# Half of a causal convolution moved from VectorE into the input products of a state-space block

### Which function is being tuned?

```python
xz = x @ in_proj_w.T
u, z = jnp.split(xz, 2, axis=-1)          # 256 channels each
u = jax.nn.silu(causal_dwconv(u, conv_w, conv_b))   # 4 taps per channel
x_dbl = u @ x_proj_w.T                    # 256 -> 8 + 16 + 16
dt, Bm, Cm = x_dbl[..., :8], x_dbl[..., 8:24], x_dbl[..., 24:]
delta = jax.nn.softplus(dt @ dt_proj_w.T + dt_proj_b)
A = -jnp.exp(A_log)
y = selective_scan(u, delta, A, Bm, Cm) + u * D
y = y * jax.nn.silu(z)
```

### What does the change do?

For half 0 the convolution becomes part of the product. GpSimd makes four weight matrices `taps[:, t, :]`, the input weights with each column scaled by the tap of its channel, from a new input `conv_rows` (the taps spread over 128 partitions, 256 KB, loaded at the start of the block). TensorE then accumulates four products in one bank, each with one of these weights and the tokens of xT shifted by t, where xT has three columns of zeros ahead. ScalarE reads the bank once, with Silu and the bias. Half 1 keeps the old way. The order within a chunk is now u half 1, the chunk's own two gates, and then u half 0.

```diff
-            raw = me.sb("raw", [P, NH2, CONV - 1 + TOK])
-            xT = me.sb("xT", [P, TOK])
+            raw = me.sb("raw", [P, CONV - 1 + TOK])
+            xT_padded = me.sb("xT", [P, CONV - 1 + TOK])
+            xT = xT_padded[:, CONV - 1:CONV - 1 + TOK]
+            conv_rows = me.sb("conv_rows", [P, CONV, P])
+            taps = me.sb("taps", [P, CONV, P])
...
         for s in range(NC + 1):
-            items += [("u", s, h) for h in range(NH2) if s < NC]
+            items += [("u", s, 1), ("gate", s, 0), ("gate", s, 1), ("u", s, 0)] if s < NC else []
             items += [("dt", 0, 0), ("dt", 0, 1)] if s == NC else []
             items += [("xd", s - 2, 0)] if s >= 2 else []
-            items += [("gate", s - 1, h) for h in range(NH2) if s >= 1]
...
-                if what == "u" or what == "gate":
-                    if h == 0:
+                if what == "u" and h == 0:
+                    pe.wait_ge(norm.copied, c + 1)
+                    if c == 0:
+                        pe.wait_ge(padded, 2)
+                        pe.wait_ge(taps_ready, CONV)
+                    for t in range(CONV):
+                        last = pe.matmul(bank(what, c, h), taps[:, t, :], xT_padded[:, c * CH + t:c * CH + t + CH],
+                                         start=t == 0, stop=t == CONV - 1)
+                    last.then_inc(made, 1)
+                elif what == "u" or what == "gate":
+                    if what == "u" or h == 0:
                         pe.wait_ge(norm.copied, c + 1)
...
                 elif what == "xd":
-                    pe.wait_ge(u_ready, NH2 * (c + 1))
+                    pe.wait_ge(u_ready, c + 1)
+                    pe.wait_ge(u_read, NH2 * c + 2)
...
                 if 2 <= s < NC + 2:
                     c = s - 2
-                    for h in range(NH2):
-                        act.wait_ge(conv, tap(c, CONV - 2, h))
-                        act.activation(u[:, h, chunk(c)], u[:, h, chunk(c)], ACT.Silu).then_inc(u_ready, 1)
+                    act.wait_ge(conv, tap(c, CONV - 2))
+                    act.activation(u[:, 1, chunk(c)], u[:, 1, chunk(c)], ACT.Silu).then_inc(u_ready, 1)
                 if s < NC:
                     norm.copy(act, s)
+                    act.wait_ge(made, product_made("u", s, 1))
+                    act.activation(raw[:, CONV - 1 + s * CH:CONV - 1 + (s + 1) * CH], bank("u", s, 1),
+                                   ACT.Copy).then_inc(u_read, 1)
                     for h in range(NH2):
-                        act.wait_ge(made, product_made("u", s, h))
-                        act.activation(raw[:, h, CONV - 1 + s * CH:CONV - 1 + (s + 1) * CH], bank("u", s, h),
-                                       ACT.Copy).then_inc(raw_copied, 1)
+                        act.wait_ge(made, product_made("gate", s, h))
+                        act.activation(gate[:, h, chunk(s)], bank("gate", s, h), ACT.Silu).then_inc(gate_ready, 1)
+                    act.wait_ge(made, product_made("u", s, 0))
+                    act.activation(u[:, 0, chunk(s)], bank("u", s, 0), ACT.Silu, bias=w["conv_b"][:, 0:1]).then_inc(u_read, 1)
                 if 2 <= s < NC + 1:
                     c = s - 2
                     act.wait_ge(made, product_made("xd", c))
                     act.activation(xd[:, chunk(c)], bank("xd", c), ACT.Copy).then_inc(xd_ready, 1)
-                if 1 <= s <= NC:
-                    c = s - 1
-                    for h in range(NH2):
-                        act.wait_ge(made, product_made("gate", c, h))
-                        act.activation(gate[:, h, chunk(c)], bank("gate", c, h), ACT.Silu).then_inc(gate_ready, 1)
...
+                    dve.wait_ge(u_read, NH2 * c + 1)
+                    dve.tensor_scalar(u[:, 1, chunk(c)], raw[:, CONV - 1 + c * CH:CONV - 1 + (c + 1) * CH],
+                                      w["conv_w"][:, 1, CONV - 1:CONV], w["conv_b"][:, 1:2],
+                                      ALU.mult, ALU.add).then_inc(own_tap, 1)
...
             norm.power(pool, 0)
+            pool.wait_ge(w.loaded, w.full)
+            pool.wait_ge(rows_loaded, 16)
+            for t in range(CONV):
+                pool.tensor_tensor(taps[:, t, :], w["in_T"][:, 0:P], conv_rows[:, t, :], ALU.mult).then_inc(taps_ready, 1)
...
+            sp.dma_start(conv_rows[:, :, :], conv_rows_dram).then_inc(rows_loaded, 16)
             start_loads(sp, loads)
```

More of the change, by code:

```diff
@@ L208, in keep_warm, with mamba @@
         pe.matmul(bank, g["ident"][:, :], columns, start=True, stop=True)
-def mamba(nc, g, w, tag, x, xn, finish, normed, loads=()):
+def mamba(nc, g, w, tag, x, xn, finish, normed, conv_rows_dram, loads=()):
     with ExitStack() as ctx:
@@ L225, in mamba, with mamba_state @@
             b_cols = mi.sb("b_cols", [P, NT, XDBL])
-            mamba_state(nc, g, w, tag + "st", x, xn, u, gate, delta, du_T, b_cols, bc_dram, neg_a, diag_d, normed, loads)
+            mamba_state(nc, g, w, tag + "st", x, xn, u, gate, delta, du_T, b_cols, bc_dram, neg_a, diag_d, normed, loads, conv_rows_dram)
         finish(gate)
-def mamba_state(nc, g, w, tag, x, xn, u, gate, delta, du_T, b_cols, bc_dram, neg_a, diag_d, normed, loads):
+def mamba_state(nc, g, w, tag, x, xn, u, gate, delta, du_T, b_cols, bc_dram, neg_a, diag_d, normed, loads, conv_rows_dram):
     with ExitStack() as ctx:
@@ L263, in mamba_state @@
         made = m.sem("made")
-        raw_copied = m.sem("raw_copied")
+        u_read = m.sem("u_read")
         padded = m.sem("padded")
@@ L272, in mamba_state @@
         du_ready = [m.sem(f"du_ready{c}") for c in range(NC)]
+        rows_loaded = m.sem("rows_loaded")
+        taps_ready = m.sem("taps_ready")
         a_exp = m.sem("a_exp")
@@ L310, in mamba_state @@
         du_banks = [2, 4, 6, 4]
-        reader = {"u": raw_copied, "xd": xd_ready, "dt": delta_ready, "gate": gate_ready}
+        reader = {"u": u_read, "xd": xd_ready, "dt": delta_ready, "gate": gate_ready}
         def at_bank(b):
@@ L324, in reads, with tap @@
         def reads(what, c, h):
+            if what == "u":
+                return NH2 * c + NH2 - h
             return c + 1 if what == "xd" else NH2 * c + h + 1
-        def tap(c, k, h):
-            return NH2 * ((CONV - 1) * c + k) + h + 1
+        def tap(c, k):
+            return (CONV - 1) * c + k + 1
         def product_made(what, c, h=0):
@@ L367, in turn_b @@
                 if k == 0:
-                    pe.wait_ge(xd_ready, NC - 1)
-                else:
-                    pe.wait_ge(gate_ready, NH2 * (NC - 1) + 1)
+                    pe.wait_ge(u_read, NH2 * NC)
                 for c in range(NB * k, NB * (k + 1)):
@@ L396, in make @@
                 what, c, h = items[k]
-                if what == "u" and h == 0:
+                if what == "u" and h == 1:
                     norm.turn(pe, c)
@@ L557, in link @@
                 dve.wait_ge(chain, links[0])
-            dve.memset(raw[:, :, 0:CONV - 1], 0.0).then_inc(padded, 1)
+            dve.memset(raw[:, 0:CONV - 1], 0.0).then_inc(padded, 1)
+            dve.memset(xT_padded[:, 0:CONV - 1], 0.0).then_inc(padded, 1)
             dve.memset(carry[:, :, :], 0.0).then_inc(cleared, 1)
@@ L567, in _ @@
                 if s == 0:
-                    dve.wait_ge(padded, 1)
+                    dve.wait_ge(padded, 2)
                     dve.wait_ge(w.loaded, w.full)
@@ L575, in _ @@
                     c = s - 1
[L576 to L581, removed]
-                    for k in range(CONV - 1):
[L583 to L588, removed]
+                    dve.wait_ge(u_read, NH2 * c + 1)
+                    dve.tensor_scalar(u[:, 1, chunk(c)], raw[:, CONV - 1 + c * CH:CONV - 1 + (c + 1) * CH],
+                                      w["conv_w"][:, 1, CONV - 1:CONV], w["conv_b"][:, 1:2],
+                                      ALU.mult, ALU.add).then_inc(own_tap, 1)
+                    dve.wait_ge(own_tap, c + 1)
+                    for k in range(CONV - 1):
+                        if k:
+                            dve.wait_ge(conv, tap(c, k - 1))
+                        dve.scalar_tensor_tensor(u[:, 1, chunk(c)], raw[:, k + c * CH:k + (c + 1) * CH],
+                                                 w["conv_w"][:, 1, k:k + 1], u[:, 1, chunk(c)],
+                                                 ALU.mult, ALU.add).then_inc(conv, 1)
             def times_u(c):
@@ L634, in _ @@
             copy_b(0)
-            dve.wait_ge(conv, tap(NC - 1, CONV - 2, 1))
-            dve.wait_ge(own_tap, NH2 * NC)
+            dve.wait_ge(conv, tap(NC - 1, CONV - 2))
+            dve.wait_ge(own_tap, NC)
             times_u(0)
@@ L688, in _ @@
                     norm.power(pool, s + 1)
-            pool.wait_ge(conv, tap(NC - 1, CONV - 2, 1))
-            pool.wait_ge(own_tap, NH2 * NC)
+            pool.wait_ge(made, product_made("xd", NC - 2))
+            pool.wait_ge(conv, tap(NC - 1, CONV - 2))
+            pool.wait_ge(own_tap, NC)
             times_u(2)
```

(10 more changed lines are left out.)

### Where does the old version spend its time?

The page is one execution under the profiler, slowest core; times in us unless marked ns, Lnnn a source line. Parts: engine busy times, 40 slices in busy tenths (PEclk is TensorE's granted clock), DMA queues, the critical chain, the costliest instruction groups (busy, mean ns, idle before and its releaser), DMA issues. The chain is left out here.

```text
span 1941.8 us, 51028 instructions
## 1 busy us (share of the span) xinstructions
PE 1830.6 (94%) x19954; PEld 1020.5 (53%) x19954; DVE 1565.7 (81%) x3442; ACT 1212.7 (62%) x2417; POOL 524.6 (27%) x524
## 2 busy tenths in 40 slices
PE   6899988999999999999999988999889999999987
PEld 2555564444455555555444435555545555555554
DVE  6999965666899999996655569999669989899855
ACT  4797624122278888887422257986444888888855
POOL 0799910000200000004000007999430000000042
PEclk9999998999999999999999999999999999999999
DMA  5122200311312222222031111222021222232200
GB/s 169 63 99 90 87 1 7 87 49 33 116 26 52 52 52 52 52 39 41 1 88 49 38 46 65 97 89 88 1 78 54 54 53 56 55 56 56 32 23 23
DMA packets 58316, 110.29 MB, mean 57 GB/s; under 512 B 18935, under 2 KB 28676, under 8 KB 56668
## 3 DMA queue, kind: packets, MB, share of 16 engines
q1 hardware_dynamic: 57788, 106.51, 21.1%
q10 hardware_dynamic: 288, 0.52, 0.1%
HBM read 90.38 MB, written 16.22 MB: 55 GB/s over the span
## 5 line engine op out<-in xcount | busy, mean ns | idle before, releaser
L1841 ACT ACTIVATE a_probs<-a_ps_k 128x512 f32<-128x512 f32 (+3 forms) x1280 | 599.1, 545 | 211.1 <-PE a_ps_k L1740 131.0
L1905 DVE TENSOR_REDUCE a_maxes<-a_ps_q 128x1 f32<-128x512 f32 x768 | 504.4, 686 | 63.5 <-PE a_ps_q L1714 60.4
L1714 PE MATMUL a_ps_q<-a_k_op,a_q_op 84*32 84x512 bf16 (+7 forms) x5120 | 523.1, 349 | 10.8 <-DVE a_maxes L1902 7.3
L1736 PE MATMUL a_ps_k<-a_q_op,a_k_op 87*32 87x512 bf16 (+7 forms) x5120 | 508.8, 349 | 4.0 <-ACT a_probs L1841 3.4
L1758 PE MATMUL a_ps_o<-a_probs,a_vh 128*32 128x512 f32 (+3 forms) x2752 | 314.6, 503 | 0.8 <-ACT a_probs L1841 0.8
L1714 PEld LDWEIGHTS a_ps_q<-a_k_op,a_q_op 72*32 72x32 bf16 (+1 forms) x5120 | 185.6, 95 | 140.3 <-DVE a_maxes L1905 53.5
L1736 PEld LDWEIGHTS a_ps_k<-a_q_op,a_k_op 75*32 75x32 bf16 (+1 forms) x5120 | 182.8, 95 | 128.7 <-ACT a_probs L1841 77.4
L1902 DVE CUSTOM_DVE_ANT_0 a_ps_q<-a_ps_q,all_c_mask_q 128x128 f32<-128x128 f32 (+3 forms) x512 | 248.2, 496 | 1.5 <-PE a_ps_q L1714 0.5
L1153 ACT ACTIVATE e_silu<-e_psg,all_me_b 128x512 f32<-128x512 f32 x128 | 87.7, 687 | 227.7 <-PE e_psg L1085 227.7
L1236 DVE SCALAR_TENSOR_TENSOR e_mid<-e_psv,all_me_b,e_silu 128x512 f32<-128x512 f32 x128 | 95.7, 749 | 127.0 <-PE e_psv L1087 123.1
L1986 POOL CAST a_max_parts<-a_neg_max 128x16 bf16<-128x16 f32 x32 | 6.3, 197 | 700.1 <-DVE a_neg_max L1910 700.1
(11 more groups left out here) (308 smaller groups left out, 2977.8 us busy)
## 6 DMA issues: line engine op xcount, KB each, us to landing
e_w_rows<-e_comb SPq DMA_DIRECT2D x64, 256.0 KB, 3.2
a_q_op<-a_q_parts SPq DMA_DIRECT2D x30, 288.0 KB
a_k_op<-a_k_parts SPq DMA_DIRECT2D x30, 288.0 KB
m0st_c_rows<-m_c_rows SPq DMA_DIRECT2D x16, 512.0 KB
m0st_later<-m_c_rows SPq DMA_DIRECT2D x16, 512.0 KB
m1st_c_rows<-m_c_rows SPq DMA_DIRECT2D x16, 512.0 KB
m1st_later<-m_c_rows SPq DMA_DIRECT2D x16, 512.0 KB
a_outputs<-a_o_sb SPq DMA_DIRECT2D x448, 18.0 KB
```

What stands on the lines that cost most here:

```text
L1714: last = pe.matmul(ps_q[32 * r:32 * r + 32, use % QB, 0:width], q_op[h % SLOT][0:NR, part(t, r)], k_op[h % SLOT][0:NR, kc * CH:kc * CH + w ...
L1736: last = pe.matmul(ps_k[32 * r:32 * r + 32, b % KB, 0:width], k_op[h % SLOT][:, part(j, r)], q_op[h % SLOT][:, c * CH + first:c * CH + fir ...
L1841: act.activation(probs[:, n % PSLOT, 0:width], ps_k[:, b % KB, 0:width], ACT.Exp).then_inc(exp_done, 1)
L1905: dve.tensor_reduce(found, bank, AX.X, ALU.max).then_inc(q_read, 1)
```

### How long did it take before?

| what | value |
|---|---|
| median of three runs | 1947.58 us |
| the profiled execution, its own time | 1943.78 us |
| span of the profile | 1941.8 us |
| TensorE (PE) busy | 1830.6 us, 94% |
| VectorE (DVE) busy | 1565.7 us, 81% |
| ScalarE (ACT) busy | 1212.7 us, 62% |
| GpSimd (POOL) busy | 524.6 us, 27% |
| input stage of the first block | 10.5 to 47.2 us |
| input stage of the second block | 1127.4 to 1163.2 us |

### Did it help?

Slower: a run takes 0.73% more time than it did.

The changed kernel takes 1962.03 us (median of 4 runs, 1957.44 to 1965.8) against 1948.01 us before (median of 4, 1945.73 to 1950.1). The ratio is 1.0073 with a 95% interval of 1.0055 to 1.0091: slower by 14 us. The profiled execution took 1957.44 us.

What follows compares the result with a forecast made beforehand. VectorE paced the middle chunks before; the added TensorE products were taken to lie wholly on the input stages' path. Stretches of +4.7, +0.4, +2.8, +2.1 and -2.3 us gave +7.7 us a block, +15 us for two: 1962 us, range 1956 to 1967.

Steps and rivals of the forecast that it cites:

- VectorE's relief: Input stage: half the convolution leaves VectorE, half of 4.06 us of taps plus 0.5 us, about 2.5 us a chunk.
- The price of a product: Half 0 on TensorE: about 0.86 us each; three more cost 2.6 us a chunk, 10.3 us a block, 20.6 us in all.
- That all of it is on the path: Input stage: all added TensorE work lengthens it, as TensorE had only 5.4 us idle in 31.3 us of four stretches.
- the floor: Input stage: even if every TensorE hole filled, a block would end 5 us later.
- The stretches: Input stage, turn to turn: first chunk +4.7 us, second +0.4, later ones +2.8 and +2.1, last -2.3; +7.7 a block.
- That the second block behaves alike: Second block's input stage, at about 1127 us: behaves like the first, so +7.7 us a block gives +15 us for two.
- That the tail and the scan stay as they are: Behind xd, the input stage's last product: the tail and the scan keep their lengths.
- The way to the other side: Half 0's products: added passes cost half, holes close; 10.3 us less 10.8 us, 1947 us; within 0.2%: 0.04, faster: 0.03.
- The total: Whole run: +7.7 us a block, +15 us for two, 1962 us; slower: 0.93.

### Why was the prediction right?

The main cause of the outcome is the work added to TensorE: half of the convolution became three more f32 products per chunk, twelve per block, and each holds TensorE for 0.86 us. With these twelve products taken out of the changed kernel, and nothing else, the input stages fell by 10.6 us in each block (45.09 to 34.53 and 44.04 to 33.44 us), and the run to 1942.96 us, a ratio of 0.9968 (0.995 to 0.9985) to the kernel before. Twelve products of 0.86 us are 10.3 us, and the other 0.3 us lie in the first chunk, whose first three products took 5.16 us in the changed kernel and 4.88 us in this one. So with TensorE setting the pace the stage pays for all of them. The rest of the change, VectorE's relief among it, gives back only 2.2 and 2.5 us (36.76 to 34.53 and 35.93 to 33.44 us). The difference, +8.3 and +8.1 us, is what the two stages grew by. With the new order on both sides, a single product for half 0 against the convolution all on VectorE, the relief shortened the stages by 4.9 us (39.39 to 34.53), of which 1.8 us are a stretch of low clock, and by 2.2 us (35.63 to 33.44).

**The price of a product.** The prediction took 0.86 us from two products that showed as 1.88 us with the drain of the last. The four products of a chunk hold TensorE for 3.44 us, and with two of the four products left, and then with one, the stages lost 0.75 to 0.95 us for each product taken out. The Trainium skill, page "FP8 and Floating Point Precision", section "TensorE Precision Notes", says that true FP32 takes four passes through the array. The trace agrees: a chunk of 512 columns at the full 2.4 GHz, four times over, is 0.853 us.

**That all of it is on the path.** The prediction argued that TensorE had only 5.4 us of holes (idle time) in the last four of the five stretches of the first block's stage, a stretch being the time from one turn to the next, less than the 10.3 us added. That gives the direction and a floor, and both hold, but not that all 10.3 us are paid. In the same stretches after the change 3.6 us of holes are left (34.16 us long, 30.54 busy), so 1.8 us of the added work went into holes, and the stage grew by 8.3 us. The 10.3 us count all five stretches and the 5.4 us only four; with the 0.7 us of the first, the floor was 4.2 us and not the 5 us that it gave. VectorE's relief was sized as 2.5 us a chunk and measured as 2.2 us (5.06 to 2.87 us for its part of the convolution). Most of it could not be cashed, because once TensorE sets the pace VectorE's idle time is worth nothing: in the third chunk it is busy 2.81 of 9.84 us. What holds the last holes open is the copy of the turned tokens on ScalarE, for which TensorE waits 1.44 and 1.35 us in the third and fourth chunks.

**The stretches.** In the first block the prediction had +4.7, +0.4, +2.8, +2.1 and -2.3 us, in sum +7.7. Measured: +5.5, +0.4, +2.8, +2.1 and -2.4, in sum +8.4 us from the windows. The term that was too small is the first chunk, by 0.8 us. Of that, 0.46 us is something the prediction did not see: GpSimd makes the scaled weights while VectorE normalises, and the copy of the turned tokens starts at 12.17 instead of 11.71 us. The rest is the slow start: the first three products take 5.16 us, where two took 3.57 us before, so the third cost 1.6 us and not 0.86.

**That the second block behaves alike.** True of the sum (+8.1 us), not of the parts. There the five stretches changed by +4.3, +2.7, +1.5, +2.1 and -2.4 us. The second block normalises only its last chunk, so VectorE had less to do in the early ones: the second stretch was 4.88 us long before with TensorE busy for 4.14 of it, against 4.67 of 7.16 us in the first block, and had less slack to set against the added products.

**That the tail and the scan stay as they are.** Holds in the first block: the first scan starts 8.3 us later (61.3 to 69.6 us) and the last 8.2 us later (236.4 to 244.6 us).

**The way to the other side.** The prediction's strongest counter was that products which share moving tokens and run back to back could cost half. They do not: the four, which share them and run back to back, take 3.44 us, 0.86 us each.

**The total.** Two blocks at +7.7 us, put as +15 us, gave 1962 us, and 1962.03 was measured. That close a hit is partly luck. The stages alone grew by 16.4 us, the median of the runs by 14.0 us, and in the two profiled executions the rest of the network came out 2.6 us shorter, in code that the change does not touch. That is no more than the rest moves by itself: in the four experiments, span and stages compared with the kernel before in the same way, the rest came out between 3.0 us shorter and 7.0 us longer. Single runs of the kernel before spread from 1942.19 us, with a mean granted clock of 0.990, to 1958.4 us, with 0.983. What made the rest shorter in that execution stays open; the interval of the ratio (10.7 to 17.7 us) holds both figures.

The new order of the gates, which came with the change, was not the cause. On the kernel before it left the run at a ratio of 0.9992 (0.9975 to 1.0008), with the first stage 2.6 us longer and the second 0.3 us shorter. Put back to the old order in the changed kernel, it left the run at 1.0072 and made the second stage 2.4 us longer: TensorE then waited 1.19 us for the scaled weights, and more of its products ran at the lower clock.

### What carries over to other kernels?

Before a convolution or another cheap vector step is folded into matmuls, count the passes: here a tap in a product cost 0.86 us of TensorE against about 0.7 us of VectorE for a tap done there (six took 4.06 us, three 2.32 us), and it went to the engine that, over the stage, had the fewer holes. Add up the holes that the receiving engine has in the stage itself: what exceeds them is a floor for the loss (10.3 less 6.1 us in the first block, and 8.3 us was measured). The relieved engine gives back only as much as it was holding up. With 8.7 us a block taken from VectorE and a single product left for half 0, the stages were just 2.2 and 2.5 us shorter than before. An order of work is worth testing apart from the work that it comes with, as it can hide a wait in one version and make one in another.

### What did the runs show of the hardware?

VectorE ran slower beside GpSimd. The timeline of the changed kernel, first block, has four tensor_scalar of VectorE beside four tensor_tensor of GpSimd:

```profile
10.04 1.56 DVE L185 TENSOR_SCALAR all_xn<-all_x,all_mean_var,all_rstd 128x128 f32<-128x128 f32 x4
10.24 1.69 POOL L700 TENSOR_TENSOR m0stin_taps<-first_m_in_T,m0stin_conv_rows 128x128 f32<-128x128 f32 x4 [0.28 <-DMA m0stin_conv_rows<-in_m_conv_rows]
10.52 1.61 PE L194 MATMUL m0stin_turned<-all_c_ident,all_xn 128*128 128x128 f32 x4 [10.52 <-DVE all_xn L185]
11.52 0.45 DVE L584 TENSOR_SCALAR m_neg_a<-m_neg_a 128x32 f32<-128x32 f32 x1
```

The four took 1.11 us before and take 1.56 us here, the small one behind them 0.45 instead of 0.17 us, and TensorE's turns stretch from 1.15 to 1.61 us with them. GpSimd was not slowed in sum: its four took 1.69 us in the second block too, where VectorE was idle for most of them. The Trainium skill, page "SBUF — State Buffer", section "SBUF: two separate sides", says that VectorE in a two-port mode and GpSimd take a shared pair of ports in turn, each for a whole instruction. The trace agrees that VectorE is held up beside GpSimd; that the ports are the reason, and in which mode VectorE ran, no row here shows.

TensorE's clock fell inside a stage that looks busy. With the new order alone on the kernel before, TensorE stood idle for 2.10 us ahead of a turn and for 0.78 us behind it, and the granted clock then read 0.53 and 0.61 over the next 4 us although TensorE was busy throughout. That is the lower level of 1.2 GHz for most of the time, and it cost 1.8 us on four products. The kernel before had almost the same pause at this place and kept a granted clock of 1.00 through it:

```profile
23.12 1.01 PE L194 MATMUL m0stin_turned<-all_c_ident,all_xn 128*128 128x128 f32 x4 [1.83 <-DVE all_xn L185]
24.91 1.95 PE L409 MATMUL m0stin_acc<-m0stin_xT,first_m_in_T 128*128 128x512 f32 x4 [0.78 <-ACT m0stin_xT L201]
```

The waits differ by 0.27 us, and what TensorE did before them differs too; one trace of each does not show what decided it.

At the start of the second block the clock was low in every one of these traces, for over 3 us before and after the change and for nearly 7 us in two others. One is the changed kernel with the gates one chunk behind, which waited 1.19 us for the scaled weights: its granted clock stayed at 0.50 until about 1148 us, while in the changed kernel the four products ran in 3.44 us from 1144.46 us. The other is the new order alone, which had no such wait. So the wait is not shown to be what kept the clock low.

In the first chunk of the first block the granted clock reads 1.00, yet two products took 3.57 us before the change, twice the 0.86 us each that they take later. The time of the products themselves is the safer reading there.
